# A graph layer's edge loop regrouped: six groups a turn in place of ten, rings of six and three, and other PSUM homes

**Trace summary.** The page is one execution under the profiler, slowest core; times in us unless marked ns, Lnnn a source line. Parts: engine busy times, 40 slices in busy tenths (PEclk is TensorE's granted clock), DMA queues, the critical chain, the costliest instruction groups (busy, mean ns, idle before and its releaser), DMA issues.

```text
span 2035.9 us, 75810 instructions
## 1 busy us (share of the span) xinstructions
PE 1785.7 (88%) x27384; PEld 1426.8 (70%) x27384; DVE 1382.1 (68%) x2820; ACT 775.2 (38%) x1464; POOL 1338.1 (66%) x1409
## 2 busy tenths in 40 slices
PE   2699988988988988988988989988988988988996
PEld 2587767767766776767767766767766766776776
DVE  7776666766766766766766666766766766766775
ACT  6343333333333433433433333433433433433431
POOL 7777777666766666766766666766766766766701
PEclk8589889988999998998989888999988998988995
DMA  8344333333333334433433332433333433333301
GB/s 205 71 92 89 76 79 83 75 80 78 81 75 81 82 72 80 84 78 72 92 71 81 82 70 70 93 74 78 83 79 70 91 72 81 83 72 79 84 22 32
DMA packets 233756, 162.38 MB, mean 80 GB/s; under 512 B 146967, under 2 KB 210585, under 8 KB 233286
## 3 DMA queue, kind: packets, MB, share of 16 engines
q1 hardware_dynamic: 162230, 76.39, 16.4%
q10 hardware_dynamic: 26813, 58.44, 9.8%
q0 software_dynamic: 44416, 22.83, 9.2%
HBM read 150.63 MB, written 6.78 MB: 77 GB/s over the span
## 4 chain that ended last, share of the span: by engine, by line
PE 76%; DVE 11%; issue 8%; DVEq 2%; SPq 1%; DMA 1%; ACT 0%; ACTq 0%
PE ps L858 38%; PE ps L830 16%; PE ps L840 7%; PE ps L816 6%; DVE q L1090 5%; PE ps L846 3%; PE ps L841 3%; DVE f_x L1060 3%; PE ps L818 2%; DVEq L1095 1%; DVE q L1083 1%; PE ps L909 1%; DMA xr<-in_x 1%; DVE f_sa L1085 1%; SPq L476 1%
## 5 line engine op out<-in xcount | busy, mean ns | idle before, releaser
L546 POOL DMA_INDIRECT f_x<-in_x,f_src x1388 | 1326.9, 956 | 607.4 <-issue 386.6
L858 PE MATMUL ps<-qf,qr 125*128 125x320 bf16 x3500 | 752.9, 310 | 0.0
L1090 DVE TENSOR_TENSOR q<-ps,f_sa 128x1008 f32<-128x1008 f32 x522 | 606.1, 1203 | 9.0
L830 PE MATMUL ps<-q,f_x 128*32 128x84 f32 (+1 forms) x12528 | 410.3, 268 | 189.9 <-DVE q L1090 95.9
L858 PE MATMUL ps<-qr 125*128 125x320 bf16 x1750 | 538.5, 308 | 0.0
L830 PEld LDWEIGHTS ps<-q,f_x 128*32 128x32 f32 x12528 | 313.2, 121 | 234.6 <-DVE q L1090 117.2
L858 PEld LDWEIGHTS ps<-qf,qr 125*128 125x128 bf16 x3500 | 337.9, 101 | 139.1
L1108 DVE TENSOR_TENSOR acc<-acc,ps 32x128 f32 x261 | 73.4, 281 | 447.9 <-PE ps L846 405.2
L677 ACT COPY f_h<-ps 126x32 f32<-126x32 f32 x261 | 49.1, 188 | 799.8 <-PE ps L841 770.0
L840 PEld LDWEIGHTS ps<-wz,f_z 128*126 128x126 f32 x2088 | 260.5, 193 | 13.1 <-ACT f_z L670 3.1
L840 PE MATMUL ps<-wz,f_z 128*126 128x32 f32 x2088 | 266.1, 271 | 2.9 <-DVE acc L1108 1.7
(11 more groups left out here) (121 smaller groups left out, 1003.0 us busy)
## 6 DMA issues: line engine op xcount, KB each, us to landing
q<-source_places ACTq DMA_DIRECT2D x175, 320.0 KB
f_rows<-edge_relation SPq DMA_DIRECT2D x261, 144.0 KB
f_rhs<-q_table SPq DMA_DIRECT2D x1566, 9.2 KB
f_x<-in_x,f_src POOLq DMA_INDIRECT x1388
f_rows<-edge_window_row SPq DMA_DIRECT2D x261, 48.0 KB
f_src<-in_src_cols SPq DMA_DIRECT2D x252, 3.0 KB, 1.7
q_table<-q SPq DMA_DIRECT2D x5, 643.1 KB
out<-qr SPq DMA_DIRECT2D x5, 280.0 KB
```

Source lines behind the costliest of these rows:

```text
L546: return nc.gpsimd.indirect_dma_start(into, None, table, bass.IndirectOffsetOnAxis(ap=index, axis=0))
L830: last = nc.tensor.matmul(z_ps[k % 2][h][j * D:(j + 1) * D, c * ZC + lo:(c + 1) * ZC], f_x[:, k % SLOTS, h * HC + c, 0:D], fw2[:, k % 2, h ...
L858: last = nc.tensor.matmul(table_ps, f_hot[:, o % HOTS, t * P:(t + 1) * P], x3[a][:, t * HW:(t + 1) * HW], start=(t == 0 and a == 0), stop= ...
L1090: nc.vector.tensor_tensor(f_w[:, k % 2, chunks, 1:NB + 1, :], vq_ps[k % 2][:, chunks, 0:NB].rearrange("p c (b o) -> p c b o", o=1).broadca ...
```

**Timings so far.**

| | before |
|---|---|
| time of the profiled execution | 2037.69 us |
| span | 2035.9 us |
| TensorE busy (matmul) | 1785.7 us, 88% |
| VectorE busy | 1382.1 us, 68% |
| ScalarE busy | 775.2 us, 38% |
| GpSimd busy | 1338.1 us, 66% |
| chain that ended last | TensorE 76%, VectorE 11%, issue 8% |
| mean granted TensorE clock | 0.896 |

**Computes.**

```python
x = h[src]; y = h[dst]; c = w_comp[etype]              # 200,000 edges, dst sorted; 12,500 nodes of 32
msg = einsum('eb,ebo->eo', c, einsum('ei,bio->ebo', x, weight))          # 16 bases
x_hat = x @ A1_w.T + A1_b
y_hat = y @ A2_w.T + A2_b + rel_emb[etype]
a = tanh(relu(sum(x_hat * y_hat, -1) / sqrt(32)))
nei = segment_sum(a[:, None] * msg, dst)
curr = h[src[last edge of each dst]] @ self_loop_weight
h_new = where(in_deg > 0, nei + curr, 0)
out = layernorm(h + relu(h_new))
```

**Change tried.** The loop body and the source ring hold six groups, and the ring of destination rows three, where they held ten and five. TensorE makes a chunk in four of six groups (168 in all) where it made one in seven of ten (175). So 42 turns stand behind the first in place of 25, the last of them with nine groups in place of eleven, and the hardware loop itself runs 41 turns in place of 24. The PSUM tiles of `weigh`, `place` and `table_sum` become two each. TensorE's order in a group was scatter, place, lookup, table sum, weigh; it is scatter, lookup, place, weigh, table sum. VectorE makes the first weights of a group before it picks and adds. ScalarE makes the one-hot behind its copies. Work in the setup is moved as well.

```diff
-    SLOTS = 10
-    RS = 5
+    SLOTS = 6
+    RS = 3
...
-    TAKEN = (1, 2, 3, 5, 6, 8, 9)
+    TAKEN = (0, 1, 3, 4)
...
-    VR = 4
+    VR = 2
...
-        hw_ps = ps[6][0:PLACES, 0:D]
-        h_ps = ps[6][HP:HP + D, GWIN:2 * GWIN]
-        table_ps = ps[7][:, 0:HW]
+        h_ps = [ps[4 + k][HP:HP + D, HCOL:HCOL + GWIN] for k in range(2)]
+        hw_ps = [ps[2 * k][0:PLACES, HWCOL:HWCOL + D] for k in range(2)]
+        table_ps = [ps[6 + k][:, 0:HW] for k in range(2)]
...
-            for k in range(RS):
+            for k in range(0, RS, 2):
                 load_q(k, k)
...
                         tanh(g, k)
-                        if taken(i, k + LEAD, peel, end) is not None:
-                            hot(i, k + LEAD, peel, end)
                         if not (peel and k < 1):
                             copy_z(g - 1, k - 1, peel and k < 3)
                         if not (peel and k < 2):
-                            copy_h(g - 2, peel and k == 2)
+                            copy_h(g - 2, k - 2, peel and k == 2)
+                        if taken(i, k + LEAD, peel, end) is not None:
+                            hot(i, k + LEAD, peel, end)
...
                 if not first:
                     pe.wait_ge(z_copied, 2 * g - 2)
+                    pe.wait_ge(h_copied, g - 1)
...
                         scatter(g, k, peel and k < 2)
-                        if not (peel and k < 2):
-                            place(g - 2, k - 2, peel and k == 2)
                         if not (end and k >= groups - 2):
                             lookup(g + 2, k + 2, row_use(i, k + 2))
+                        if not (peel and k < 2):
+                            place(g - 2, k - 2)
+                        if not (peel and k < 1):
+                            weigh(g - 1, k - 1)
                         if taken(i, k + LEAD, peel, end) is not None:
                             table_sum(i, k + LEAD, peel)
-                        if not (peel and k < 1):
-                            weigh(g - 1, k - 1, peel and k == 1)
...
                         coming = taken(i, k + 1, peel, end) is not None
+                        if not (peel and k < 2):
+                            places(g - 2, k - 2, peel and k < 4)
+                        weights(g, k, peel and k < 2)
                         if coming:
                             pick(i, k + 1, peel)
-                        if not (peel and k < 2):
-                            places(g - 2, k - 2, peel and k < 4)
                         if not (peel and k < 3):
-                            add_h(g - 3, base, peel and k == 3)
+                            add_h(g - 3, k - 3, base, peel and k == 3)
                         if coming:
                             choose(i, k + 1, peel)
...
-                        spread(g, k, peel and k < 2)
+                        spread(g, k)
```

**Effect.** New time over old: 1.0625, so slower.

The changed kernel takes 2170.43 us (median of four runs, 2165.26 to 2170.71) against 2039.09 us before: a ratio of 1.0625, 95% interval 1.0567 to 1.0683. It is slower by 131 us, where 28 us had been forecast. The kernel before was timed anew beside each set of runs, and its fast runs had a mean of 2050 us beside the first four experiments and of 2039 us beside the last two; each ratio goes by the set of its own run.

What follows compares the result with a forecast made beforehand. TensorE was taken to bound the loop: 217 us outside it plus 41 turns of 45.1 us gave 2066 us, range 1975 to 2125, against a break-even turn of 44.4 us; slower by over 0.3% had 0.65.

Steps and rivals of the forecast that it cites:

- 217 us outside the loop: Time outside the hardware loop: 253 us before, 217 us after, with fewer groups in first turn and end, seven sums fewer.
- The step that failed first: At a turn's end on TensorE: 4.2 us in place of 5.4, part of the first gap hidden by waiting for VectorE.
- The step that failed second: Three groups in the loop: early weights save some 0.5 us, lookup ahead of place costs about 0.8; net 0 to 0.4 more.
- The sum of 5.78 us at a turn's end: Kernel before, after TensorE's gaps: the next 30 products take 5.78 in place of 4.18 us, counted into the 5.4 us.
- the 74.3 us of a turn: Kernel before, a turn of ten groups: three times 20.53 us, plus 7.36 and 5.4 us.
- the new turn's terms: Turn of six groups: 41.1 to 41.9 us for two threes plus 3.2 to 5 for its end, given as 45.1.
- Seven sums fewer: Table sums overall: seven fewer, counted in the 217 us; seventeen more turn ends were to cost more than they save.
- The early weights: VectorE's chain in a group without a sum: making weights early takes some 0.5 us out; the new order helps little.
- GpSimd did not set the pace: GpSimd's gathers, one each 1.25 us: 32 a turn of six, a floor of 40 us, under the 41.1 of its groups.

Runs made afterwards that it cites:

- the first four experiments: Changed kernel with homes and orders put back, 1875.44 us; weigh behind the table sum, 2040.24; 14 unread products added, 1942.58; TensorE's body of twelve groups, 2171.17.
- the last two: Changed kernel with weigh behind the sum and one-hot ahead of copies, 1953.02 us; with homes and orders put back except VectorE's new order, 1870.58 us.

**Why the prediction named the right side, and the wrong size and cause.**

The forecast was 2066 us, with a range of 1975 to 2125; 2170 us were measured. It said: a turn's end costs 4 to 5 us, there are 17 more of them, so the kernel gets slower by 28 us. The side came out by luck. A turn's end cost next to nothing, and with that alone put right the forecast's own sum (217 us outside the loop and 41 turns of twice 20.5 to 20.9 us) gives about 1919 us, faster than before. What made the kernel slower was a term that the forecast had put at almost nothing.

**The main cause.** The loss is TensorE's new order, through the clock. In a group without a table sum TensorE waits 1.12 and 0.39 us for VectorE, and the granted clock falls from 1.00 to 0.50, 2.4 to 1.2 GHz. The changed order puts weigh, eight and two fp32 products, between that wait and the dense sum of 30 products. At half clock weigh takes 2.40 us in place of 1.32, and the sum behind it, in which the clock comes back, 5.49 or 7.01 in place of 4.18. The kernel stood 698 us at half clock, where the one before stood 423. With 14 products that nobody reads put into the wait, the clock stayed at 1.00 through the loop and the changed kernel took 1942.58 us, 228 us less. With weigh behind the sum and ScalarE's one-hot ahead of its copies, as before, it took 1953.02 us and stood 257 us at half clock, with a wait for VectorE as long as before that edit. So with the first wait filled there is no fall; and with both waits there, the order of the work sets how often the clock falls and how long it stays low. The Trainium skill says in "TensorE: Matmul & The Clock Gate", section "What's actually happening", that the throttled state is the default and activity releases it; the trace agrees, with 0.50 behind the wait and 1.00 in the table sum.

**The step that failed first: a turn's end costs 4.2 us and there are more of them.** Before, TensorE found no instruction for 1.87 and 2.15 us at the end of each turn of ten groups. I took that as the price of a turn. It was the price of fetching the body again: the instruction queue moved 4.57 MB before and 0.29 MB after, none of it in the loop. With TensorE's body doubled to twelve groups and nothing else changed, the queue moved 4.19 MB. A body of six groups is not fetched again, so 41 turn ends cost less than 24 did. The size of the transfers stood on the page before, at 4.57 MB over 24 turns about 0.19 MB for each, and the prediction didn't use it.

**The step that failed second, and makes the loss: the new order adds 0 to 0.4 us to three groups.** Those took 20.5 us before, I allowed 20.5 to 20.9, and they took 23.9 on the mean. With 23.9 us and nothing for a turn's end the forecast's sum gives 217 plus 41 times 47.8, 2177 us, where 2170 were measured. I summed durations at full clock and left out that the same row is longer at half clock. The row that warned stood in the profile before: a sum of 5.78 us behind a gap, beside 4.18. With the clock held at full by the filler, three groups take 21.1 us. The 2.8 us between 21.1 and 23.9, 84 times, are 235 us, close to the 228 that the filler gave back.

**A smaller term, also missed.** A group with a sum went from 7.36 to 7.85 us at full clock. Place between scatter and lookup ran inside scatter's end, both in 1.23 us; behind lookup the two take 1.54 us. And weigh's first eight products take 0.99 us behind place and 0.80 behind the sum. Behind place their first weight load waits 0.20 us for ScalarE's copy of the scatter's result (at 1007.26 in the trace after). Behind the sum it waits for nothing: in the trace before it starts at 1017.67, ahead of the last sum product's end at 1017.97, an end that the profile models. The Trainium skill says in "Perfetto Trace Analysis", section "Tensor Engine Instruction (MATMUL, LD_WEIGHTS)", that the engine can pull a weight load ahead of matmuls in flight; the trace agrees, with those 0.30 us. The 0.31 us of place, 261 times, are 81 us, and the kernel with weigh and ScalarE put back is 78 us above the grouping alone. In threes of groups without half clock that kernel takes 20.75 us and the grouping alone 19.72, and place's three times 0.31 are 0.93 of the 1.03 us between them. That place is the cause of those 78 us is argued from the rows; the run of it alone wasn't made.

**Two slips in the sum.** The sum of 5.78 us at a turn's end lies behind the 12.77 us that were measured from sum to sum, and the 74.3 us of a turn leave its longer part out: the turns of the kernel before took 75.3 us on the mean. And the middle of the new turn's terms, 41.1 to 41.9 and 3.2 to 5 us, is 45.6 us and not 45.1, which would have made the forecast 2087 us. Neither comes near the 131 us.

**What was right.** Seven sums fewer at 4.18 us are 29 us. The early weights gave little: nothing that can be measured beside the grouping alone (1870.58 against 1875.44 us), and by the trace 0.5 us for three groups only where the clock stayed up. And GpSimd did not set the pace.

**The change in its parts.** The smaller loop and rings alone, with homes and orders as before, took 1875.44 us, 0.9153 of the kernel before, 164 us under the 2039 us of the kernel before beside the result, and 174 under the kernel before as it was timed beside it. As an estimate the fetch gaps (24 times 4.0 us, 96 us), the seven sums (29) and 74 us less at half clock (worth at most 37) come to at most 162 us. What the moved setup gave was not separated; it and the choice of the base leave some 10 us open. The orders and homes then added 295 us. Weigh put back behind the sum, with its PSUM home in the other bank, gave 130 of them back (2040.24 us), and ScalarE's order put back as well another 87 (1953.02 us); 78 are left for the rest. ScalarE's order alone was not run, nor were the homes.

**What to carry to other kernels.**

Write the durations of a chain at the clock that its stretch will have. Short waits are enough to bring it down: 1.12 and 0.39 us in the changed kernel, and 0.40 and 0.38 us where VectorE's new order was put on the grouping alone. The 0.39 us that were left with the filler never did. Behind such a wait try the dense products first and the small fp32 products behind them, as here. Read the instruction queue's bytes before a loop is resized: a body that is fetched again in each turn and one that is not have different prices for a turn's end. And take a change that joins a regrouping with a reordering apart, since here one part gained 8.5% and the other lost more.

**What the runs showed that I had not expected.**

Added work made a kernel faster: 1148 more products took 228 us off, since 1.14 us of filler in each such wait of the loop held the clock at 1.00 from 300 to 1700 us. TensorE's loop body of twelve groups was fetched again in every turn, 4.19 MB in all, and one of six was not, 0.29 MB. And the fetch gap did not move the time where it fell into a wait for another engine, 2171.17 us with it and 2170.43 without, though it made that wait 1.8 us longer: the clock was back the sooner behind it.
